# The second copy of the high query halves: every head pair by VectorE, no DMA

### What is the reference?

```python
def attention(x, bias, mask):                  # three layers, one after the other
    xn = layernorm(x)
    q = (xn @ Wq).reshape(b, n, 16, 64).transpose(0, 2, 1, 3)   # layers 1, 2: l2norm(q) * q_scale
    k, v = split(xn @ Wkv)                     # layers 1, 2: l2norm(k) * k_scale
    k, v = with_null_row(k, v, cond_64)
    sim = einsum('bhid,bjd->bhij', q, k) * scale + bias   # layer 0: bias is an input, 16 x 512 x 512
    sim = where(causal | ~mask, neg, sim)      # layers 1, 2: bias from a small network of i - j
    out = einsum('bhij,bjd->bhid', softmax(sim), v)
    return layernorm(out.reshape(b, n, 1024) @ Wo)

x = x + moe(x, cond_64)
x = x + attention_0(x, fside_16xSxS_0, mask_bk0)
x = x + attention_1(x, None, mask_bf1)
x = x + attention_2(x, None, mask_bf1)
```

### What was edited?

The DMA that copied the high halves of pairs 1 to 7 of each layer is gone, and with it its semaphores. VectorE, which made the copy for pair 0 alone, now makes it for all 8 pairs, at the same place of its body, just ahead of the sum of the null scores. TensorE waits for one counter.

```diff
-        qB_first = sem("qB_first")
-        qB_copied = [sem(f"qB_copied{n}") for n in range(2)]
+        qB_copied = sem("qB_copied")
...
             for layer in range(3):
                 for n in range(PAIRS):
                     it = Item(layer, n)
-
-                    if n + 1 < PAIRS:
-                        w = slice(0, TILES[layer] * P)
-                        sp.wait_ge(qT_copied, it.count(1, 2))
-                        sp.dma_start(qB[(n + 1) % 2][0:DH, :, w], qT[(n + 1) % 2][0:DH, :, w]).then_inc(qB_copied[(n + 1) % 2], 16)
...
                     if h == 0 and t == 0:
-                        if it.n == 0:
-                            pe.wait_ge(qB_first, layer + 1)
-                        else:
-
-                            seen = it.n // 2 + (PAIRS // 2 - 1) * layer if it.n % 2 == 0 else it.n // 2 + 1 + PAIRS // 2 * layer
-                            pe.wait_ge(qB_copied[it.n % 2], 16 * seen)
+                        pe.wait_ge(qB_copied, it.count(1, 1))
...
-                    if it.n == 0:
-
-                        dve.wait_ge(qT_copied, it.count(1, 1))
-                        vec.tensor_copy(qB[0][0:DH, :, 0:tiles * P], qT[0][0:DH, :, 0:tiles * P]).then_inc(qB_first, 1)
+                    dve.wait_ge(qT_copied, it.count(1, 1))
+                    vec.tensor_copy(qB[it.n % 2][0:DH, :, 0:tiles * P], qT[it.n % 2][0:DH, :, 0:tiles * P]).then_inc(qB_copied, 1)
```

### Where does the old version spend its time?

The page is one execution under the profiler, slowest core; times in us unless marked ns, Lnnn a source line. Parts: engine busy times, 40 slices in busy tenths (PEclk is TensorE's granted clock), DMA queues, the critical chain, the costliest instruction groups (busy, mean ns, idle before and its releaser), DMA issues.

```text
span 397.5 us, 9353 instructions; the slowest of 8 cores (384.0 to 397.5 us)
## 1 busy us (share of the span) xinstructions
PE 326.1 (82%) x3310; PEld 261.0 (66%) x3310; DVE 301.3 (76%) x933; ACT 242.8 (61%) x636; POOL 147.0 (37%) x208
## 2 busy tenths in 40 slices
PE   3599986978773776995999859999989886899893
PEld 2266564447562665894887847889977775588782
DVE  2569999787872655895857487999999377899974
ACT  3447362243790656897641348999998404699960
POOL 3544563357511112210005385555520055556201
PEclk9859999999995968999799888999999999899998
DMA  6919990007399997169220002233323000000000
GB/s 133 255 23 306 342 303 16 1 2 228 47 99 232 208 276 234 38 143 183 57 54 1 0 2 68 68 68 75 76 68 85 25 0 2 7 16 15 16 4 26
DMA packets 20606, 37.78 MB, mean 95 GB/s; under 512 B 4688, under 2 KB 11344, under 8 KB 19536
## 3 DMA queue, kind: packets, MB, share of 16 engines
q1 hardware_dynamic: 20560, 37.18, 37.2%
HBM read 31.99 MB, written 2.88 MB: 88 GB/s over the span
## 4 chain that ended last, share of the span: by engine, by line
PE 35%; DVE 29%; DMA 12%; issue 9%; POOL 6%; ACT 5%; SPq 2%; DVEq 0%; POOLq 0%; ACTq 0%
DMA qB<-qT 10%; PE bank L970 6%; PE bank L804 5%; DVE over L1748 5%; PE bank L958 4%; PE bank L959 4%; DVE over L1758 3%; PE bank L831 3%; DMA over<-in_experts_dram 2%; PE bank L725 2%; DVE x L1493 2%; PE bank L989 2%; PE bank L990 2%; PE bank L991 2%; DVE over L1385 2%
## 5 line engine op out<-in xcount | busy, mean ns | idle before, releaser
L1748 DVE CUSTOM_DVE_ANT_0 over<-bank,bias_space,sn 128x512 f32<-128x512 f32 (+3 forms) x160 | 86.5, 554 | 28.2 <-POOL bias_space L556 15.1
L1264 ACT ACTIVATE over<-over,nmax 128x512 f32<-128x512 f32 (+3 forms) x160 | 91.4, 575 | 18.1 <-DVE nmax L1748 18.1
L1758 DVE SCALAR_TENSOR_TENSOR over<-bank,over 128x512 f16<-128x512 f32 (+1 forms) x128 | 73.4, 580 | 13.9 <-ACT over L1274 13.7
L1274 ACT ACTIVATE over<-bank 128x512 f16<-128x512 f32 (+1 forms) x128 | 65.6, 520 | 25.4 <-PE bank L970 24.5
L970 PE MATMUL bank<-ident,over 128*128 128x128 f32 x416 | 68.1, 282 | 9.0 <-DVE over L1758 5.2
L958 PE MATMUL bank<-kh,qT 128*128 128x512 f16 (+3 forms) x160 | 51.8, 332 | 21.0 <-DMA qB<-qT 18.8
L970 PEld LDWEIGHTS bank<-ident,over 128*128 128x128 f32 x416 | 49.0, 145 | 19.8 <-ACT over L1264 8.1
L959 PE MATMUL bank<-kl,qB 65*128 65x512 f16 (+3 forms) x160 | 52.0, 333 | 0.0
L989 PE MATMUL bank<-vh,over 128*128 128x64 f16 x416 | 44.0, 197 | 0.5 <-DVE over L1758 0.5
L991 PE MATMUL bank<-vh,over 128*128 128x64 f16 x416 | 44.0, 197 | 0.0
L990 PE MATMUL bank<-vl,over 128*128 128x64 f16 x416 | 44.0, 197 | 0.0
(11 more groups left out here) (175 smaller groups left out, 727.8 us busy)
## 6 DMA issues: line engine op xcount, KB each, us to landing
bias_space<-in_bias_dram SPq DMA_DIRECT2D x8, 1280.0 KB, 17.4
bias_space<-bias_rows SPq DMA_DIRECT2D x64, 128.0 KB, 3.1
over<-in_experts_dram SPq DMA_DIRECT2D x10, 384.0 KB, 10.3
bias_rows<-over SPq DMA_DIRECT2D x2, 1280.0 KB, 19.0
over<-in_L_cond_Wq_dram SPq DMA_DIRECT2D x2, 1024.0 KB, 6.4
over<-in_L_cond_Wout_dram SPq DMA_DIRECT2D x2, 1024.0 KB, 8.9
qB<-qT SPq DMA_DIRECT2D x14, 128.0 KB, 2.3
wq<-in_L_cond_Wq_dram SPq DMA_DIRECT2D x1, 1024.0 KB, 13.9
```

What stands on the lines that cost most here:

```text
L1264: nc.scalar.activation(w, w, ACT.Exp, bias=nmax[it.n % 2][:, t, h:h + 1], scale=-1.0, accum_out=rsum[it.n % 2][:, t, h:h + 1]).then_inc(ex ...
L1274: nc.scalar.activation(prh[h][:, at:at + n], psT[number % 2][:, 0:n], ACT.Copy, scale=PROB_SCALE).then_inc(prT_high, 1)
L1748: vec.tensor_tensor_reduce(pr[h][:, offs[t]:offs[t] + n], psS[number % 3][:, 0:n], bt, negd, sn[it.n % 2][:, t, h:h + 1], ALU.add, ALU.min ...
L1758: vec.scalar_tensor_tensor(prl[h][:, at:at + n], psT[number % 2][:, 0:n], PROB_SCALE, prh[h][:, at:at + n], ALU.mult, ALU.subtract).then_i ...
```

### What were the times without the change?

| | before |
|---|---|
| median of 3 runs | 399.45 us |
| the profiled execution's own time | 399.28 us |
| its span (core 1, the slowest) | 397.5 us |
| spans of cores 0 to 7 | 396.7, 397.5, 390.0, 389.8, 387.4, 384.0, 390.6, 394.9 us |
| PE, DVE, ACT, POOL busy | 82%, 76%, 61%, 37% |
| layer 0 | slices 11 to 22 of the 40 below |

### Faster or slower?

Change in run time: -4.4%.

The changed kernel takes 380.83 us, the median of 10 runs (378.15 to 383.45), against 399.66 us for the one before; the ratio is 0.956, interval 0.9515 to 0.9601: 18.8 us faster. The prediction, 388.0 us with 382.5 to 394.0, had the direction and missed the size.

What follows compares the result with a forecast made beforehand. VectorE was taken to bound the steady part of all three layers, with waits on the queries' second copy on top in layer 0. 399.45 - 22.8 + 2 + 12.9 - 1.5 = 390, 385 with fewer collisions; predicted 388.0 us, 382.5 to 394.0.

Steps and rivals of the forecast that it cites:

- layer 0's waits on the copy: Layer 0: TensorE starts its first score product of four pairs only when the queries' second copy lands, 18.8 us in all.
- the gaps: VectorE idle ahead of the first mask of layer 0's pairs 2, 3, 4 and 7: 9.49, 5.32, 3.63, 4.38, together 22.8 us.
- late biases: Layer 0: bias loads keep their DMA time, so pair 6, some 20 us earlier, may wait about 2 us for its bias.
- the price of the copies: 21 copies added to VectorE: 0.6, 0.75 and 0.5 us a pair in layers 0, 1 and 2, 12.9 us in all.
- 1.5 of it hidden: Over the three layers, short idle times on VectorE hide part of the added copies' 12.9 us, entered as 1.5 us.
- GpSimd's power operation: Layer 1: the copy falls inside this 1.66 us operation and would wait for its end, up to 1.2 us a pair.
- the small null-score operation: Layer 1, VectorE: the 0.62 us operation behind the copy now waits less, leaving about 0.75 us net a pair.
- GpSimd's subtraction of the low half: Layer 0: the first copy took 1.25 us, against 0.41 alone, ending just after GpSimd's work on the query halves.
- the likeliest case: Whole kernel: 388 us, between the sum of 390 and 385 with copies that collide less.

### Why was the prediction right in direction and 7 us short?

**The main cause.** The kernel is 18.8 us faster because SyncE's DMA queue lost a short copy that delayed layer 0 in two ways. First, TensorE waited for it: 18.8 us in four waits of layer 0 before, on the slowest core, and 1.2 us for VectorE's copies now. Second, SyncE's program waited for the queries of pair 1 ahead of that copy, and with it waited the first 1280 KB store of bias rows behind it, issued at 105.7 us then and at 93.0 us now. The part of the kernel from the start of layer 0's pairs to that of layer 1's fell from 126.6 to 107.6 us. With SyncE's waits alone put back it was 116.4 us: 8.8 of the 19.0 us are the order of issue. They appear as two stops of TensorE, 6.6 to 8.3 us together, ahead of matmuls of which all inputs were there; the changed kernel has at most 1.0 us at these places on the same cores. With transfers of the same size behind those waits, that nobody used, it was 120.7, 4.3 us more. With such transfers and no waits it was 107.7, so traffic alone is not the cause. The remaining 5.9 us, from 120.7 to 126.6, come with TensorE's dependence on the landing, less what VectorE's copies cost; about 4 of them lie behind pair 7, the last one. These shares depend on the order in which they are taken: with the DMA copies kept, the early store alone gave only 2.4 us.

**Right: where the change acts.** The prediction said that layer 0's waits on the copy set its pace and that all four go. With VectorE's copies in layer 0 alone that part took 107.9 us, with the DMA in layer 0 alone 125.0 us. Layers 1 and 2 gave nothing.

**Right only in part: why the gaps go.** The prediction put all of the gaps down to the wait for the copy. With VectorE copying and nobody waiting for the DMA, but SyncE's waits and transfers kept, the two longest pairs still took 17.1 and 15.6 us, against 19.5 and 16.1 before and 9.3 and 9.6 in the changed kernel. So these two gaps would not have gone with the dependence alone; that they went is owed to the wait that left SyncE's program with the copy, which the prediction did not see.

**Too small: what layer 0 gives back.** This is the first term that was mis-sized. The prediction summed the gaps to 22.8 us and took 2 off for late biases, 20.8 net. In the profiles the removed time is about 25 us: pairs 0 to 7 of layer 0 took 77.8 us before and, with periods that nothing delays (4.73, 8.33, four of 9.02 and 8.40 us), would take 57.5; the way to layer 1 shortened by 4.7. Two things were left out. One is what follows a gap. Windows of TensorE in the kernel before, core 1, around the last wait: length, busy time (count), granted clock, DMA share, GB/s.

```profile
184.30:188.60 4.30, 0.49 (x8) 0.83 0.94 175
188.60:193.00 4.40, 4.40 (x41) 0.50 0.56 127
193.00:198.80 5.80, 5.80 (x75) 0.91 0.03 6
```

After 0.49 us of work in 4.3 us, the granted clock was 0.50, the lower level of 1.2 GHz, while TensorE was busy throughout 4.4 us. In the changed kernel, core 6, where pair 7 starts at 166.5 us, the windows are (length, then for PE, PEld, DVE, ACT and POOL busy time, granted clock, DMA share, GB/s):

```profile
163.00:168.00 5.00, 5.00 (x93) 4.28 (x92) 5.00 (x21) 5.00 (x15) 0.00 (x0) 1.00 0.67 176
168.00:178.00 10.00, 8.71 (x109) 7.58 (x107) 8.23 (x27) 8.49 (x28) 0.00 (x0) 1.00 0.58 150
```

With the transfers kept and nobody waiting for them, the way from pair 7 to layer 1 took 45.6 us (50.9 before), so the 4.7 us belong to TensorE's wait on the last copy. How much of them is the stop itself, the clock and the refilling of the pipeline was not separated. The other omission is the wait in SyncE's program. The prediction read the removed lines as one transfer, and not as something that later issues stand behind. It reckoned with late biases as the next limit and charged 2 us. With SyncE's waits kept, 8.8 us stayed behind TensorE's waits on the copy, and these were mostly other stops of TensorE: VectorE waited at most 0.8 us for a bias on seven of eight cores.

**Wrong: the price of the copies.** The miss is as large, and here a mechanism failed. The prediction charged 12.9 us for 21 copies on VectorE, 1.5 of it hidden: 0.6, 0.75 and 0.5 us a pair in the three layers. Measured is 3.1 us over the undelayed periods in layer 0, other delays there included, then 1.1 us in layer 1, 0.7 on the way to layer 2 and 2.2 in layer 2: 7.1 us. The step that failed is that the copy in layer 1 would wait for the end of GpSimd's power operation. It took 0.41 us inside it. What it took from VectorE is 0.34 us to the start of the next instruction; the small null-score operation behind it, which ends with GpSimd's next operation either way, shrank from 0.62 to 0.30 us; and 0.18 us reappeared ahead of the pair's second mask. Together that is the 0.19 us by which the pair's period grew. In layer 0 four of the seven copies did wait as predicted, 0.94 us against 0.41 us, for GpSimd's subtraction of the low half; moved ahead of it, they took 0.41 us and the period fell from 9.34 to 8.83 us. The Trainium skill, in "SBUF — State Buffer" under "SBUF: two separate sides", describes the port pair that VectorE and GpSimd share as an exclusive lock held for a whole instruction. The subtraction in layer 0 agrees (0.94 us); the power operation over 8 elements a partition does not, since the copy ran through inside its 1.66 us.

**The sum again.** 25 us removed less 7.1 us of cost is 17.9 us, near the measured 18.8; the prediction's 20.8 less 11.4 was 9.4, stretched to 11.5 for the likeliest case. Both terms missed in the same direction, by about 4 us each, so their errors added up.

### What carries over to other kernels?

Before removing a DMA, read two things in the issuing engine's program: what waits for its landing, and what stands behind the wait ahead of its issue. A short transfer that waits for compute, placed ahead of a large one that is ready, holds that large one back; here such waits, put back alone, cost 8.8 of 19 us. Look at both at once: the early store with the copies kept gave 2.4 us, and of the whole 19.0 only 5.9 went with the dependence while the store was late. Where an engine shares time with another, price a moved operation from a row in which it overlaps the very same kind of work: a copy beside GpSimd's wide subtraction took 0.94 us, beside its power of 8 elements 0.41.

### What did the runs show that was not expected?

- With SyncE's waits alone put back, and so the bias-row store late, TensorE stopped for 4.58 us ahead of a matmul of which all inputs were there, put down to "issue", while the DMA engines were at nine tenths; on seven of eight cores there was such a stop of 3.4 to 5.1 us at this place. The kernel before with only its store issued early had one of 3.3 to 5.1 us on six of eight cores, the changed kernel 1.0 us on its slowest core. On all eight cores the stop ended 1.2 to 1.6 us after a 16 KB packet of the DMA queue "q8 instruction", and a second stop 256 TensorE instructions later did the same; in the changed kernel the first of these packets came at 106.4 us on core 4, with the store late at 119.3 us. The Trainium skill's "Runtime: NRT & Kernel Launch", under "Instruction fetch mechanics", has each engine's sequencer fetch its instructions through a DMA queue of its own. The packets fit that; that the stops are such fetches is not shown, as no run here moved them alone.
- ScalarE's queue did not shield a small transfer from large ones on SyncE's: 12.81 us for 128 KB, against 13.72 for the same pair's copy in SyncE's queue, and 2.3 us as the median of the 14 copies of this size in layers 0 and 1 of the kernel before (6.6 us over layer 0's seven).
